# Attention with maxima and turned weights over two PSUM banks per instruction, and reordered engine lists

### What does this kernel compute?

```python
x = x + tanh(g_xattn) * attention(layernorm(x), ctx, ctx)     # softmax(q k^T / 4) v, then @ w_o.T + b_o
h = layernorm(x)
logits = h @ Wg;  top 2 of softmax(logits) give weights cw
y_e = silu(h @ W1[e] + b1[e]) @ W2[e] + b2[e]
x = x + tanh(g_ffn) * (sum_e cw[:, e] * y_e + 0.1 * (silu(h @ Ws1 + bs1) @ Ws2 + bs2))
```

### Which lines change?

Maxima, high half and low half of the turned weights are taken for two banks (eight heads) in one instruction, at every odd group; the semaphores are raised by two. The lists of the three engines in the attention step are reordered: on TensorE the Q projection of block t+2 comes before turn 2, the K projection before attends 1 to 3; on VectorE the normalising of block t moves to the end of its own step. In the expert front the placement lists, the token table and the first expert's turned input are moved to other steps.

```diff
+        def two_banks(g):
+            return ps[:, g:g + 2, :].rearrange("p b (n k) -> p (b n) k", n=4)
             # ScalarE
             def turned(b, g):
-                act.wait_ge(pt_mm, GRP * b + g + 1)
-                wait(act, av_mm, GRP * (b - 1) + g + 1)
-                act.activation(pt[g][0][:], four(g), ACT.Copy).then_inc(pt_hi, 1)
+                if g % 2:
+                    act.wait_ge(pt_mm, GRP * b + g + 1)
+                    wait(act, av_mm, GRP * (b - 1) + g + 1)
+                    act.activation(pt_two[g // 2][0][:], two_banks(g - 1), ACT.Copy).then_inc(pt_hi, 2)
...
-                if live(t, NB):
-                    expo(t, par, 2)
-                    turned(t, 1)
                 b = t + 2
                 if live(b, NB):
                     act.wait_ge(acts_mm, b + 1)
                     wait(act, v_mm, b - 1)
                     act.activation(acts[par][0][:], turn_ps, ACT.Copy).then_inc(acts_hi, 1)
+                if live(t, NB):
+                    expo(t, par, 2)
+                    turned(t, 1)
             # VectorE
             def maxima(b, par, g):
-                dve.wait_ge(s_mm, GRP * b + g + 1)
-                dve.tensor_reduce(mx[par][:, 4 * g:4 * g + 4], four(g), AX, ALU.max, negate=True).then_inc(smax, 1)
+                if g % 2:
+                    dve.wait_ge(s_mm, GRP * b + g + 1)
+                    dve.tensor_reduce(mx[par][:, 4 * g - 4:4 * g + 4], two_banks(g - 1), AX, ALU.max,
+                                      negate=True).then_inc(smax, 2)
             def turned(b, g):
-                dve.wait_ge(pt_hi, GRP * b + g + 1)
-                dve.tensor_tensor(pt[g][1][:], four(g), pt[g][0][:], ALU.subtract).then_inc(pt_ready, 1)
+                if g % 2:
+                    dve.wait_ge(pt_hi, GRP * b + g + 1)
+                    dve.tensor_tensor(pt_two[g // 2][1][:], two_banks(g - 1), pt_two[g // 2][0][:],
+                                      ALU.subtract).then_inc(pt_ready, 2)
...
             # end of VectorE's step (before: behind the maxima of groups 0 and 1, for block t - 1)
+                if live(t, NB):
+                    dve.wait_ge(av_mm, GRP * t + GRP)
+                    dve.reciprocal(rec[:], av_ps[:, :, DH]).then_inc(norm_self, 1)
+                    wait_apart(dve, spare, norm_self, t + 1)
+                    wait(dve, ot_mm, t)
+                    dve.tensor_tensor(on[:].rearrange("p (h w) -> p h w", h=NH), av_ps[:, :, 0:DH],
+                                      rec[:].unsqueeze(2).to_broadcast([P, NH, DH]), ALU.mult).then_inc(on_ready, 1)
             # TensorE, second half of the step
+                b = t + 2
+                if live(b, NB):
+                    pe.wait_ge(acts_ready, b + 1)
+                    project(b, par, 0, WQ)
                 if live(t, NB):
+                    turn(t, 2)
                     attend(t, 0, par)
-                    turn(t, 2)
...
-                if live(t, NB):
-                    attend(t, 1, par)
                 if live(t, NB):
                     turn(t, 3)
                 b = t + 2
                 if live(b, NB):
-                    pe.wait_ge(acts_ready, b + 1)
-                    project(b, par, 0, WQ)
-                if live(t, NB):
+                    project(b, par, KB, WK).then_inc(qk_mm, 1)
+                if live(t, NB):
+                    attend(t, 1, par)
                     attend(t, 2, par)
-                b = t + 2
-                if live(b, NB):
-                    project(b, par, KB, WK).then_inc(qk_mm, 1)
-                if live(t, NB):
                     attend(t, 3, par)
             # expert front, VectorE
-                if isinstance(j, int) and j < NT // BATCH // 2:
-                    lanes(2 * j)
-                    lanes(2 * j + 1)
-                if isinstance(j, int) and j == 4:
+                if isinstance(j, int) and 1 <= j <= NT // BATCH // 2:
+                    lanes(2 * j - 2)
+                    lanes(2 * j - 1)
+                if isinstance(j, int) and j == 5:
                     step_tables()
                     gates()
-                if isinstance(j, int) and j == 5:
-                    token_table()
             # expert front, TensorE
-                if isinstance(j, int) and 1 <= j <= NT // BATCH // 2:
-                    for n in (2 * j - 2, 2 * j - 1):
+                if isinstance(j, int) and 2 <= j <= NT // BATCH // 2 + 1:
+                    for n in (2 * j - 4, 2 * j - 3):
```

More of the change, by code:

```diff
@@ L210, in attention @@
         bias_h = v["w1_hl"][0][0:2, 0:8 * D].bitcast(F16)
-        pt = [[late[1][:, (2 * g + i) * TB:(2 * g + i + 1) * TB].bitcast(F16).rearrange("p (n k) -> p n k", n=4)
-               for i in range(2)] for g in range(GRP)]
+        pt_two = [[late[1][:, (2 * m + i) * 2 * TB:(2 * m + i + 1) * 2 * TB].bitcast(F16).rearrange("p (n k) -> p n k", n=8)
+                   for i in range(2)] for m in range(GRP // 2)]
+        pt = [[pt_two[g // 2][i][:, g % 2 * 4:g % 2 * 4 + 4, :] for i in range(2)] for g in range(GRP)]
         rec = buf("rec", [P, NH])
@@ L501, in step @@
                     maxima(t, par, 0)
+                if live(t, NB):
                     maxima(t, par, 1)
-                b = t - 1
-                if live(b, NB):
[L505 to L510, removed]
                 b = t - 2
@@ L518, in step @@
                                              op0=ALU.mult, op1=ALU.add).then_inc(x2_ready, 1)
+                b = t - 4
+                if live(b, NB):
+                    dve.wait_ge(lr_mm, b + 1)
+                    dve.tensor_scalar(v["logits"][:, bass.ds(b, 1), :].rearrange("p n e -> p (n e)"), logit_ps,
+                                      1 / WSCALE, None, ALU.mult).then_inc(lr_ready, 1)
                 b = t + 1
@@ L530, in step @@
                     maxima(t, par, 2)
[L531 to L534, removed]
                 if live(t, NB):
                     maxima(t, par, 3)
-                if live(b, NB):
[L538 to L544, removed]
+                b = t - 1
+                if chunk_live(b, more):
+                    dve.wait_ge(w_hi, b + 1)
+                    dve.scalar_tensor_tensor(out=chunk_to(b, o, 1), in0=stage[o][:], scalar=WSCALE,
+                                             in1=chunk_to(b, o, 0), op0=ALU.mult, op1=ALU.subtract)\
+                       .then_inc(w_split[o], 1)
+                b = t + 2
+                if live(b, NB):
+                    dve.wait_ge(acts_hi, b + 1)
+                    dve.tensor_tensor(acts[par][1][:], turn_ps, acts[par][0][:], ALU.subtract).then_inc(acts_ready, 1)
                 if live(t, NB):
@@ L550, in step @@
                     dve.tensor_tensor(ot[1][:], ot_ps, ot[0][:], ALU.subtract).then_inc(ot_ready, 1)
+                b = t - 2
+                if live(b, NB):
+                    dve.wait_ge(x2_ready, b + 1)
+                    dve.bn_stats(st2[par][:], x2[par][:]).then_inc(ln2_self, 1)
+                    wait_apart(dve, spare, ln2_self, b + 1)
+                    dve.bn_aggr(mv2[par][:], st2[par][:]).then_inc(ln2_stats, 1)
+                if live(t, NB):
+                    turned(t, 1)
                 b = t + 3
@@ L555, in step @@
                     dve.bn_stats(st1[o][:], xs[o][:]).then_inc(ln1_self, 1)
-                if live(t, NB):
-                    turned(t, 1)
-                if live(b, NB):
                     wait_apart(dve, spare, ln1_self, b + 1)
                     dve.bn_aggr(mv1[o][:], st1[o][:]).then_inc(ln1_stats, 1)
-                b = t + 2
-                if live(b, NB):
-                    dve.wait_ge(acts_hi, b + 1)
-                    dve.tensor_tensor(acts[par][1][:], turn_ps, acts[par][0][:], ALU.subtract).then_inc(acts_ready, 1)
                 if live(t, NB):
                     turned(t, 2)
+                if live(t, NB):
+                    turned(t, 3)
                 b = t - 3
@@ L570, in step @@
                     dve.tensor_tensor(xnt[o][:, 1], xnt_ps, xnt[o][:, 0], ALU.subtract).then_inc(xnt_ready, 1)
-                if live(t, NB):
-                    turned(t, 3)
                 b = t + 1
@@ L691, in step @@
                 if live(t, NB):
-                    attend(t, 1, par)
-                if live(t, NB):
                     turn(t, 3)
-                b = t + 2
-                if live(b, NB):
-                    pe.wait_ge(acts_ready, b + 1)
-                    project(b, par, 0, WQ)
-                if live(t, NB):
-                    attend(t, 2, par)
                 b = t + 2
@@ L704, in step @@
                 if live(t, NB):
+                    attend(t, 1, par)
+                    attend(t, 2, par)
                     attend(t, 3, par)
@@ L974, in step @@
                         ins.then_inc(h_used, 1)
-                    if i == 2 and is_expert(j + 1) and not is_front(j):
+                    if i == 2 and is_expert(j + 1):
                         act.wait_ge(xbt_mm, j + 2 - NFRONT)
```

(19 more changed lines are left out.)

### Where does the old version spend its time?

How to read it: one execution, slowest core, us unless ns; L and a number is a source line. 1 busy time by engine, 2 the same in 40 slices (tenths; PEclk the granted TensorE clock), 3 DMA queues, 4 the chain that set the end, 5 groups by cost and what they waited for, 6 DMA issues and landing times.

```text
span 1037.0 us, 29413 instructions
## 1 busy us (share of the span) xinstructions
PE 909.3 (88%) x10110; PEld 800.0 (77%) x10111; DVE 623.7 (60%) x1146; ACT 630.0 (61%) x1442; POOL 292.4 (28%) x411
## 2 busy tenths in 40 slices
PE   3788788788788777699899999999999999999993
PEld 3677677677677656588788999989889998888882
DVE  4899999999888856996332332333323323325655
ACT  2888888888887845466445545555555455554440
POOL 5133343343333221003111211211212112006775
PEclk9899999999999957899899999999999999999997
DMA  3233433433222113446311111111111111115664
GB/s 107 74 113 109 128 121 106 130 118 93 71 73 71 53 52 104 132 143 216 100 52 52 45 46 51 48 54 40 51 51 43 48 50 50 43 32 171 208 207 127
DMA packets 78916, 92.89 MB, mean 90 GB/s; under 512 B 9656, under 2 KB 72000, under 8 KB 78848
## 3 DMA queue, kind: packets, MB, share of 16 engines
q1 hardware_dynamic: 70240, 72.26, 22.1%
q0 software_dynamic: 6816, 18.62, 6.4%
q10 hardware_dynamic: 1792, 1.09, 0.4%
HBM read 62.84 MB, written 29.10 MB: 89 GB/s over the span
## 4 chain that ended last, share of the span: by engine, by line
PE 43%; POOL 7%; DVE 6%; issue 3%; DMA 2%; SPq 0%; ACT 0%; POOLq 0%; DVEq 0%
PE ps L91 14%; PE ps L93 14%; PE ps L92 14%; POOL w_h L946 3%; POOL w_l L946 3%; PE ps L1224 2%; DMA b_sb<-in_w 1%; DVE yg L1066 1%; DVE w_l L1133 1%; DVE yg L1061 1%; DVE a_l L1129 1%; DVE og L1141 1%; DVE og L1107 0%; ACT w_h L985 0%; DMA w_l<-ydisp,pos_all 0%
## 5 line engine op out<-in xcount | busy, mean ns | idle before, releaser
L971 ACT ACTIVATE a<-ps,b_sb 128x256 f32<-128x256 f32 x312 | 130.8, 471 | 172.0 <-PE ps L93 172.0
L1129 DVE TENSOR_TENSOR a_l<-a,a_h 128x2048 f16<-128x2048 f32 x54 | 123.8, 2293 | 104.1 <-ACT a_h L981 104.0
L91 PE MATMUL ps<-xbt_h,w_h 128*128 128x256 f16 x624 | 171.5, 275 | 4.5 <-DVE xbt_l L1181 4.5
L92 PE MATMUL ps<-xbt_l,w_h 128*128 128x256 f16 x624 | 171.4, 275 | 0.0
L93 PE MATMUL ps<-xbt_h,w_l 128*128 128x256 f16 x624 | 171.4, 275 | 0.0
L93 PE MATMUL ps<-w_h,a_l 128*128 x624 | 170.1, 273 | 0.0
L92 PE MATMUL ps<-w_l,a_h 128*128 x624 | 170.1, 273 | 0.0
L91 PE MATMUL ps<-w_h,a_h 128*128 x624 | 170.1, 273 | 0.0
L405 ACT ACTIVATE w_h<-ps,mx 128x128 f32<-128x128 f32 x512 | 144.1, 395 | 17.3 <-DVE mx L488 16.4
L1181 DVE TENSOR_TENSOR xbt_l<-ps,xbt_h 128x512 f16<-128x512 f32 x39 | 27.0, 692 | 205.4 <-ACT xbt_h L977 205.4
L593 PE MATMUL ps<-ident,w_h 128*128 128x128 f32 x512 | 88.6, 300 | 37.2 <-ACT w_h L405 37.0
(11 more groups left out here) (203 smaller groups left out, 2514.5 us busy)
## 6 DMA issues: line engine op xcount, KB each, us to landing
ydisp<-og SPq DMA_DIRECT2D x39, 256.0 KB, 2.1
stage<-in_w SPq DMA_DIRECT2D x16, 512.0 KB, 4.0
b_sb<-in_w SPq DMA_DIRECT2D x16, 512.0 KB, 5.2
xs<-in_x SPq DMA_DIRECT2D x32, 128.0 KB, 2.0
cs<-in_ctx SPq DMA_DIRECT2D x32, 128.0 KB, 2.1
xr<-in_x SPq DMA_DIRECT2D x32, 128.0 KB, 2.3
x_dram<-x SPq DMA_DIRECT2D x32, 128.0 KB, 2.1
xrow<-xn SPq DMA_DIRECT2D x32, 128.0 KB, 1.7
```

The lines of the kernel that those rows point to most:

```text
L91: eng.matmul(out, stationary[0], moving[0], start=start, stop=False)
L92: eng.matmul(out, stationary[0], moving[1], start=False, stop=False)
L971: ins = act.activation(a32[:, f * R:(f + 1) * R], h_ps(f), ACT.Silu, scale=1 / WSCALE, bias=b1_sb[:, bass.ds(own_e * FB + f, 1)] if is_exp ...
L1129: dve.tensor_tensor(a[par][1][:], a32[:], a[par][0][:], ALU.subtract).then_inc(a_ready, 1)
```

### How fast was the old version?

| | |
|---|---|
| time, median of 3 runs | 1039.63 us (1038.13 to 1040.25) |
| the profiled execution's own time | 1038.8 us |
| its span | 1037.0 us |
| TensorE busy, whole span | 909.3 us (88%) |
| VectorE busy, 200 to 280 us (attention) | 75.46 of 80 us |
| ScalarE busy, 200 to 280 us | 67.98 of 80 us |
| TensorE busy, 200 to 280 us | 65.00 of 80 us |
| TensorE busy, 380 to 420 us (start of the front) | 25.77 of 40 us |
| TensorE busy, 560 to 900 us (experts) | 340.00 of 340 us |

### What was expected?

It took VectorE and the once-per-block chain through shared PSUM banks to bind attention nearly equally. 1.1 us a step over 32 blocks gave +35 us, the front -6: 1039.6 + 35 - 6 = 1068 us, range 1040 to 1090.

### Faster or slower?

Slower: a run takes 7.6% more time than it did.

The changed kernel takes 1118.24 us (median of 4 runs, 1116.18 to 1120.66) against 1038.88 us before in the same comparison: a ratio of 1.0764, 95% interval 1.0737 to 1.0791. It is slower by 79 us. The profiled execution took 1117.75 us, its span is 1116.0 us.

A forecast was written before the change was run, and what follows sets the result against it.

The forecast's parts named there:

- What binds: Attention loop: VectorE, busy about 95%, and a chain closing once per block through four shared PSUM banks bind at nearly equal length.
- The 11.65 us step: Attention step before the change, 236.34 to 247.99 us; its last low half ends 1.6 us before the next maxima.
- Little to save on VectorE: VectorE in attention: a doubled maxima or low half takes 1.2 us, where two single ones span 1.29 us.
- The price list of the chain: Attention step: first exponential +0.5 us, last high half +0.35, last low half +0.5, attends +0.3, fewer ScalarE copies -0.15.
- The credit for the lists: Attention: new lists give back 0.4 us a step through the earlier K projection and normalising leaving the head of VectorE's step.
- the price of the coarser grain: Attention chain: doubled instructions lengthen each step by 1.5 us, before the 0.4 us given back by the lists.
- The front: Expert front: TensorE waits 8.8 us for placement lists; moving them one step later is credited with 6 us.
- The opposite case: VectorE alone sets the attention step, lists hide the longer chain: 15 us and the front's 6 saved, 1018 us; faster: 0.15.

### Why the prediction had the direction right and the size wrong

The forecast was 1068 us, 29 us slower, with a range up to 1090; the kernel took 1118.24 us, 79 us slower.

The main cause: high and low halves of the turned weights over two banks lengthen the chain that closes once per block through the four shared PSUM banks (scores, maxima, exponentials, transposes, high half, low half, attend, next scores). With the halves bank by bank and all else of the change in place, the doubled maxima too, the kernel took 1035.7 us, so the doubled halves cost 82.5 us. The doubled maxima cost 10.6 us while the halves are single (1025.1 us with nothing doubled); no run had doubled halves and single maxima. The new lists with the new front gain 16 us (1025.1 against 1041.0). With the maxima doubled and only the first pair of halves doubled the kernel took 1063.4 us, with only the last pair 1107.5.

Point by point:

- **What binds.** The prediction named two limits of nearly the same length, VectorE and the closed chain. That held. At full clock a step before is 10.90 us with VectorE busy 10.64, and still 10.90 us where VectorE is busy for 9.51 only and waits 1.2 us for scores; after, the chain alone sets it, 13.21 us with VectorE busy 10.74. The 11.65 us step from which the prediction read the chain was not a typical one: its granted clock was 0.85, and 7 of 28 steps were like it.
- **Little to save on VectorE.** It put a doubled instruction at 1.2 us; it measured 1.22. Two single maxima spanned 1.29 us, so a pair saves about 0.07 us. The Trainium skill ("Vector Engine (DVE) Microarchitecture Reference", section "Measured stream behaviour on trn2") puts the fixed cost of an instruction at about 75 ns after queue overlap, and the trace agrees.
- **The price list of the chain.** The prediction priced four places at which the coarser grain lengthens the chain, +1.5 us a step in all. They are the right places. With the same new lists in both kernels, in two steps at full clock where VectorE has room (10.21 and 13.05 us), doubling made the part up to the last exponentials 0.55 us longer (forecast +0.5 for the later first exponential, less 0.15 for fewer copies), the last high half 0.42 (+0.35), the last low half 0.61 (+0.5) and the attends with the next scores 0.40 (+0.3): 1.98 us for 1.5.
- **The credit for the lists.** The prediction let the new lists give back 0.4 us a step. With nothing doubled they took the mean step from 11.14 to 10.79 us, but that the sizes meet is in part luck. Where VectorE fills the step nothing shows at full clock (10.90 and 10.92 us); where it has room, the step fell from 10.90 us to between 10.21 and 10.49; and about 0.2 us of the mean is TensorE's clock, at 1.00 in all steps instead of 0.85 in every fourth. With all instructions doubled the new lists are worth far more: in the old lists that kernel took 1202.8 us, 85 us above the changed one.
- **The step that failed: the price of the coarser grain, +1.5 us a step, was one entry short.** With the new lists in both kernels the mean step went from 10.79 to 13.63 us, +2.84. What the prediction overlooked is that in the new list of TensorE attend 0 stands ahead of the transposes of the normalised rows and of turn 3 (the transposes of the last group of weights), and attend 0 now waits for a low half of two banks. ScalarE stood idle 1.40 us behind the last exponentials, and the last high half came 0.9 us later than its own length accounts for. Moving attend 0 behind those transposes and turn 3, nothing else, brought the time from 1118.2 to 1088.5 us, and the step at full clock from 13.21 to 12.32 us.
- **TensorE's clock.** The forecast had no term for it. The changed kernel's steps run from 13.05 us at a granted clock of 1.00 to 14.33 at 0.83; their mean is 13.63, 0.42 us over the full-clock step of 13.21, against 0.24 us before (11.14 and 10.90) and nothing with the lists alone. In the 11.65 us step of the kernel before, the clock was 1.00 up to 240 us, 0.50 from 241 to 243 and 1.00 again from 244; TensorE was busy 1.94 of the 3.66 us before it fell, and all the time from 240 until it rose. The Trainium skill ("TensorE: Matmul & The Clock Gate", part 1) says that a clock gate holds the array at 1.2 GHz unless activity releases it to 2.4; the 0.50 and 1.00 of this step agree with two such levels.
- **The front.** It credited 6 us for the placement lists. The waits for them fell only from 8.8 to 6.8 us, the wait for the first expert's low half (4.5 us) went, and a new one of 4.0 us for the gathered rows came, since the token table is ready a step later. The front took 101.1 us before and 101.4 after: the term is zero. This rests on the traces; the front was not tried by itself.

Per step the sum was +1.1 us (+1.5 less 0.4) and measured +2.49 (+2.84 less 0.35). Of the 2.84 the missing stall is 0.9 and the lower clock 0.4; that leaves 1.5 for the listed places. On the bare chain they cost 1.98, but where VectorE fills the step of the lists alone, doubling costs 0.5 us less (10.92 to 13.21, +2.29, instead of +2.84): that they come to the forecast 1.5 is partly luck too. The opposite case, in which VectorE alone sets the step, fell: it needs the chain to be hidden, and with doubled halves VectorE waited 72.1 us for high halves.

The Trainium skill ("Advanced Engine Details and Errata", section "The Read-Write Bubble") advises tiles of 512 or 1024 elements, since the memory latency shows between instructions of VectorE and ScalarE, and lists reads over several PSUM banks with one instruction among the ways around it. The engine time here agrees in sign (high halves 66.3 us instead of 80.6), but the kernel lost: the halves lay on a chain of dependent instructions, where a longer instruction delays the next engine by its added length (0.42 us for the last high half, 0.61 us for the last low half).

What stays open: why the clock fell in 24 of 28 steps with only the last pair doubled (mean 0.79 from 40 to 340 us) and less with both pairs (0.92), what doubled halves would cost with single maxima, and which move among the lists brings their 16 us.

### What carries over to other kernels?

Before fusing two instructions, ask whether the engine is short of time or the chain is short of slack: fusing saves a fixed cost (0.07 us a pair here) but hands on its result only when both parts are done (0.4 to 0.6 us later here), to each engine in turn. When a producer gets coarser, reread the in-order list of every consumer: whatever stands behind the first use waits too, even if it needs nothing of it, and that was 30 us here. Look also at how long the chain is where the busiest engine has room: when VectorE's work in a step fell from 10.64 to 9.51 us in the kernel before, the step stayed at 10.90 us. A reordering and a fusion that come together should be timed apart: the lists alone were 16 us faster than the kernel before.

### What did the runs show of the hardware?

- One ScalarE or VectorE instruction can read 1024 float32 columns over two PSUM banks in less than twice the time of 512 in one: 1.22 us on VectorE against 0.68 for 512, and 1.04 us on ScalarE against 0.63.
- TensorE's clock has a price of its own. The same step of the kernel with only the last pair of halves doubled took 12.27 us at a granted clock of 0.99 and 13.68 us at 0.75, with the same 146 matmuls, 8.51 and 10.99 us of TensorE's time.
- The clock does not follow TensorE's idle time alone. With the lists alone TensorE was idle 2.2 us of a step (10.92 less 8.70), and the granted clock was 1.00 from 40 to 340 us; the kernel before left as much idle (10.90 less 8.68), and every fourth step ran at 0.85; with the first pair doubled it was 3.1 us (11.79 less 8.68), and 26 of 28 steps ran at full clock.
